# Transformer block pair: attention scores of the second layer issued before the maximum is subtracted, residual sums kept in PSUM, and a new order of work

### What is the reference?

```python
# layer 0: 16 heads of 64; layer 1: 16 heads of 8
h = layernorm(x, ln1_g, ln1_b)
x = x + attention(h, h, sa_wq, sa_wk, sa_wv, sa_wo, sa_bo)
h = layernorm(x, ln2_g, ln2_b)
x = x + attention(h, context, ca_wq, ca_wk, ca_wv, ca_wo, ca_bo)
h = layernorm(x, ln3_g, ln3_b)
# layer 0: a * gelu(gate) between the two products; layer 1: gelu(h @ w1.T + b1) @ w2.T + b2
x = x + feed_forward(h)

# attention
scores = einsum('bihd,bjhd->bhij', q, k) * d_head ** -0.5
out = einsum('bhij,bjhd->bihd', softmax(scores, axis=-1), v) @ wo + bo
```

### Which lines change?

In units 4 and 5 the scores with keys on the partitions become tasks of their own, F, that open the bank; E only adds the negated maximum of one block afterwards. In unit 4 the first F handles four blocks, whose banks hold no scores, and waits for no maximum; the last four blocks are in two groups of two. Unit 5 has four groups of two. The combination of unit 4's two partial maxima becomes a task M. In layer 1's attention a task r puts the residual into PSUM with a product by the identity, both halves of o add to the same bank, VectorE's adds are gone, the layer norm's statistics read PSUM, and ScalarE copies the sum to X (xc). Layer 0's down product starts from the residual in the same way. All four lists are new, and so is the division of the copies and normalizations between engines (ACT_COPIES from 17 to 16 entries, DVE_NORMS from 5 to 6). k50 and v50 move from between down01 and k41 to earlier places, and P40 from ahead of ln21 to behind down01.

```diff
 ORDER = {
     "pe": """
...
-        T31 ln20 T32 T33 gate00 up00 T34 T35 T36 down00 PV30 T37 ln30 o30 PV31 warm00 warm00 q40 o31 k40 warm00 P40 ln21
-        warm00 warm00 v40 gate01 up01 down01 k50 ln31 warm00 v50 k41 P41 warm00 v41 E40 E41 E42 E43 PV40 PV41 PV42 PV43
-        o40 o41 warm40 warm40 warm40 warm40 ln40 warm40 warm40 warm40 q50 warm40 P50 P51 E50 E51 E52 E53 PV50 PV51 PV52
-        PV53 o50 o51 warm50 warm50 ln50 warm50 warm50 warm50 up10 up11 down10
...
+        T14 T15 q21 P20 P21 T16 T17 PV10 PV11 P22 P23 T20 o10 o11 v10 T21 T22 k50 ln11 T23 T24 q30 T25 T26 q31 T27 P30
+        P31 PV20 PV21 P32 o20 o21 P33 T30 warm00 warm00 T31 ln20 T32 v50 gate00 T33 T34 up00 T35 T36 down00 T37 PV30
+        PV31 o30 o31 ln30 warm00 warm00 warm00 k40 ln21 warm00 q40 gate01 up01 warm00 down01 P40 ln31 warm00 warm00 k41
+        warm00 warm00 v41 v40 P41 F40 F41 E40 E41 E42 E43 F42 E44 E45 E46 E47 PV40 PV41 PV42 PV43 r40 o40 o41 warm40
+        warm40 warm40 warm40 warm40 ln40 warm40 warm40 warm40 q50 P50 warm40 P51 F50 E50 E51 F51 E52 E53 F52 E54 E55 F53
+        E56 E57 PV50 PV51 PV52 PV53 r50 o50 warm50 o51 warm50 warm50 ln50 warm50 warm50 up10 up11 down10
     """,
...
     "dve": """
...
+        stat21 ln30 z21 ln21 q40 up01 stat31 S40 z31 S41 ln31 S42 S43 v41 v40 S44 S45 S46 M41 M42 M40 S47 M43 V40 V41
+        stat40 z40 ln40 down01 q50 S50 S51 S52 S53 S54 S55 S56 S57 V50 V51 stat50 z50 ln50 down10
...
+SECOND = {4: ((0, 1, 2, 3), (4, 5), (6, 7)), 5: ((0, 1), (2, 3), (4, 5), (6, 7))}
...
-                    elif kind == "E":
...
+                    elif kind == "r":
+
+
+                        pe.wait_ge(exp_ready, nth(exp_ready, "X", u, 3))
+                        pe.wait_ge(x_bias, nth(x_bias, "z", u - 1, 0))
+                        mm(banks[BANK1["o", u, 0]][:, 0:D], ident, X[:, 0, :], start=True, stop=False)
+                    elif kind == "F":
                         cross = UNITS[u][1]
-                        pe.wait_ge(ident2_ready, 1)
-                        if (u, i) == (4, 1):
+                        blocks = SECOND[u][i]
+                        pe.wait_ge(q1_last, nth(q1_last, "q", u, 0))
+                        if (u, i) == (4, 0):
+
+                            pe.wait_ge(k1_ready, nth(k1_ready, "k", 4, 1))
                             for x in counts.last_sides:
                                 released(x)
...
+                        for n in blocks:
+                            if u == 4 and i:
+                                pe.wait_ge(part_max, nth(part_max, "S", 4, n))
+                            elif u == 5:
+                                pe.wait_ge(max_done, nth(max_done, "S", 5, n))
                         for tt in range(TT):
-                            for n in range(2):
-                                group, copy = heads[2 * n]
+                            for n in blocks:
+                                group, copy = n % 4, 2 * (n // 4)
                                 r = SLOT * group
...
+                                mm(score_bank_of(BLOCKS * u + n)[:, tt * S:(tt + 1) * S], k1[cross][r:r + SLOT, tt * P:(tt + 1) * P],
+                                   q1[r:r + SLOT, copy:copy + 2, :], start=(tt == 0), stop=False, tile_position=(r, 0))
+                    elif kind == "E":
+                        cross = UNITS[u][1]
+                        group, copy = i % 4, 2 * (i // 4)
+                        pe.wait_ge(ident2_ready, 1)
+                        pe.wait_ge(max_done, nth(max_done, "M", 4, group) if u == 4 else nth(max_done, "S", 5, i))
+                        b = score_bank_of(BLOCKS * u + i)[:, :].rearrange("p (t j c) -> p t j c", t=TT, j=2)
+                        for j in range(2):
+
+                            last = mm(b[:, :, j, :], neg_max1[:, cross, group, copy + j:copy + j + 1].to_broadcast([P, P]), ident2[:, :, :],
+                                      start=False, stop=(j == 1))
                         last.then_inc(shifted, 1)
...
+                        if u == 0:
+                            pe.wait_ge(x_bias, nth(x_bias, "z", 2, i))
+                            mm(b[:, 0:D], ident, X[:, i, :], start=True, stop=False)
...
+                    elif kind == "xc":
+                        act.wait_ge(stats_done, nth(stats_done, "stat", u, i))
+                        fn(X[:, i, :], bank_of(sum_of(u, i))[:, 0:D], ACT.Copy).then_inc(x_copied, 1)
...
+                        elif u < 3:
+                            dve.wait_ge(x_ready, nth(x_ready, "add", 2 * u - 2 + i, 1))
+                        else:
+                            dve.wait_ge(side_ready, nth(side_ready, *sum_of(u, i)))
+                        x_now = X[:, i, :] if u < 3 else bank_of(sum_of(u, i))[:, 0:D]
+                        nc.vector.bn_stats(stats[:, i, :], x_now).then_inc(stats_done, 1)
...
+                        if u >= 3:
+                            dve.wait_ge(x_copied, nth(x_copied, "xc", u, i))
...
+                    elif kind == "M":
+                        dve.wait_ge(part_max, nth(part_max, "S", 4, 4 + i))
+                        tt_op(neg_max1[:, 0, i, :], neg_max_part[:, 0, i, :], neg_max_part[:, 1, i, :], ALU.min).then_inc(max_done, 1)
```

More of the change, by code:

```diff
@@ L56 @@
     "pe": """
-        ln00 ln01 k00 q00 q01 k01 P00 q02 v03 k02 q03 P01 k11 k03 P02 T00 v00 v01 T01 v11 P03 P10 T02 T03 v10 v13 T04
-        v02 k10 T05 P11 P12 T06 T07 PV00 PV01 o00 o01 T10 P13 T11 T12 ln10 T13 q20 q21 T14 T15 k13 P20 P21 T16 T17 k12
-        PV10 PV11 o10 o11 P22 P23 T20 T21 ln11 v12 q30 T22 T23 q31 T24 T25 P30 P31 T26 T27 PV20 PV21 P32 o20 o21 P33 T30
-        T31 ln20 T32 T33 gate00 up00 T34 T35 T36 down00 PV30 T37 ln30 o30 PV31 warm00 warm00 q40 o31 k40 warm00 P40 ln21
-        warm00 warm00 v40 gate01 up01 down01 k50 ln31 warm00 v50 k41 P41 warm00 v41 E40 E41 E42 E43 PV40 PV41 PV42 PV43
@@ L62 @@
-        o40 o41 warm40 warm40 warm40 warm40 ln40 warm40 warm40 warm40 q50 warm40 P50 P51 E50 E51 E52 E53 PV50 PV51 PV52
-        PV53 o50 o51 warm50 warm50 ln50 warm50 warm50 warm50 up10 up11 down10
+        warm00 ln01 warm00 ln00 warm00 warm00 q00 k00 v00 v03 q03 P00 k01 q01 q02 k02 P01 k03 v01 P02 T00 T01 k11 v02
+        P03 T02 k12 T03 P10 PV00 T04 T05 k13 T06 T07 P11 P12 PV01 T10 T11 o00 o01 k10 T12 v11 T13 P13 ln10 v13 q20 v12
+        T14 T15 q21 P20 P21 T16 T17 PV10 PV11 P22 P23 T20 o10 o11 v10 T21 T22 k50 ln11 T23 T24 q30 T25 T26 q31 T27 P30
@@ L64 @@
     """,
     "act": """
[L66 to L69, removed]
@@ L70 @@
-        X56 X57 glu10 up10 up11
+        wsplit02 wsplit01 q00 wsplit03 k00 v00 v03 q03 k01 q01 S00 ctx10 q02 k02 S01 k03 v01 S02 S03 k11 S04 S05 v02 k12
+        S06 S07 S10 PV00 S11 k13 S12 S13 PV01 T10 T11 S14 k10 S15 v11 T13 v13 q20 S16 S17 T14 T15 v12 q21 T17 S20 S21
+        S22 S23 PV10 PV11 S24 S25 S26 T20 v10 T21 T22 k50 S27 q30 T25 q31 T26 T27 S30 S31 S32 PV20 PV21 S33 S34 S35 T30
+        S36 S37 gate00 T35 T36 xc30 T37 PV30 PV31 k40 gate01 xc31 k41 X40 X41 X42 X43 X44 X45 X46 X47 xc40 X50 X51 X52
@@ L71 @@
+        X53 X54 X55 X56 X57 xc50 glu10 up10 up11
     """,
     "dve": """
[L73 to L76, removed]
@@ L77 @@
-        N33 S35 add20 N34 add21 stat20 S36 z20 S37 ln20 N35 T32 N36 T33 T34 up00 T36 down00 N37 stat30 z30 ln30 add30
-        q40 add31 stat21 z21 ln21 S40 v40 S41 S42 up01 down01 stat31 z31 ln31 S43 v50 S44 S45 S46 v41 S47 V40 V41 add40
-        add41 stat40 z40 ln40 q50 S50 S51 S52 S53 S54 S55 S56 S57 V50 V51 add50 add51 stat50 z50 ln50 down10
+        stat01 stat00 z01 ln01 z00 ln00 hl00 wsplit01 q00 k00 q03 S00 S01 k01 q01 ctx10 q02 N00 k02 S02 N01 k03 down00
+        S03 S04 S05 N02 N03 T00 T01 k11 N04 S06 T02 N05 T03 S07 N06 S10 S11 k12 N07 T04 T05 N10 N11 T06 T07 S12 k13 S13
@@ new lines @@
+        S14 N12 S15 N13 add00 add01 N14 stat10 k10 z10 ln10 N15 T12 S16 S17 q20 N16 N17 S20 S21 q21 T16 S22 S23 N20 N21
+        N22 S24 S25 S26 N23 N24 add10 add11 stat11 z11 N25 S27 ln11 N26 T23 T24 N27 q30 S30 S31 q31 N30 S32 S33 N31 N32
+        S34 S35 add20 add21 stat20 S36 N33 N34 z20 S37 ln20 N35 N36 T31 T32 v50 N37 T33 T34 up00 stat30 add30 z30 add31
+        stat21 ln30 z21 ln21 q40 up01 stat31 S40 z31 S41 ln31 S42 S43 v41 v40 S44 S45 S46 M41 M42 M40 S47 M43 V40 V41
+        stat40 z40 ln40 down01 q50 S50 S51 S52 S53 S54 S55 S56 S57 V50 V51 stat50 z50 ln50 down10
@@ L80 @@
     """,
     "pool": """
-        stat00 stat01 wsplit02 wsplit03 wsplit10 id00 N01 wsplit11 N02 N03 N04 N05 N06 N07 N10 N11 z01 z00 N12 N13
-        stat10 N15 N16 N17 N21 N22 stat11 N23 N24 N25 N27 N30 N31 z11 z10 N32 N33 stat20 z20 N34 N35 N37 stat30 stat21
-        z21 stat31 z31 z30 stat40 z40 stat50 z50
+        stat01 stat00 wsplit02 wsplit03 wsplit10 wsplit11 N00 N01 N02 N03 N04 N05 N06 N07 N10 N11 z00 N13 stat10 z10 N15
+        N20 N21 N22 z01 N23 N24 stat11 N25 N26 N27 id00 N31 stat20 N33 N34 N35 N36 z20 N37 z11 stat30 z30 stat21 z21
@@ L85 @@
+        stat31 stat40 z40 z31 stat50 z50
     """,
@@ L99 @@
 ACT_COPIES = frozenset((
```

(66 more changed lines are left out.)

2 lines of the change are left out of this document (removed).

### What does the profiler show before the change?

How to read it: one execution, slowest core, us unless ns; L and a number is a source line. 1 busy time by engine, 2 the same in 40 slices (tenths; PEclk the granted TensorE clock), 3 DMA queues, 4 the chain that set the end, 5 groups by cost and what they waited for, 6 DMA issues and landing times.

```text
span 149.1 us, 3301 instructions; the slowest of 8 cores (140.0 to 149.1 us)
## 1 busy us (share of the span) xinstructions
PE 129.8 (87%) x1224; PEld 106.7 (72%) x1224; DVE 85.6 (57%) x226; ACT 77.4 (52%) x218; POOL 45.3 (30%) x62
## 2 busy tenths in 40 slices
PE   0399899999999999999999999569999966998483
PEld 0269585689989997999888879458666755666382
DVE  0656696959474939985899246644400274843620
ACT  3046889989569776986794321600232200068011
POOL 2406448563845025624961202020000002000110
PEclk9999999999999999999999999965555699999959
DMA  5899999200000000000000000000000000000000
GB/s 92 218 306 260 384 314 309 98 0 4 0 0 4 0 0 7 0 7 0 0 4 0 0 0 7 0 0 0 4 0 0 0 0 4 0 0 4 0 0 18
DMA packets 3567, 7.63 MB, mean 51 GB/s; under 512 B 416, under 2 KB 1600, under 8 KB 3424
## 3 DMA queue, kind: packets, MB, share of 16 engines
q1 hardware_dynamic: 3040, 6.59, 14.6%
q10 hardware_dynamic: 400, 0.44, 1.5%
q0 software_dynamic: 112, 0.39, 1.0%
HBM read 7.36 MB, written 0.07 MB: 50 GB/s over the span
## 4 chain that ended last, share of the span: by engine, by line
PE 65%; DVE 13%; POOL 6%; ACT 5%; DMA 4%; issue 4%; SPq 1%; DVEq 0%; ACTq 0%
PE bank L652 8%; PE bank L664 6%; PE bank L618 6%; PE bank L690 6%; PE bank L713 6%; PE bank L647 5%; DMA wqk_sa_f<-in_wqk_sa 4%; PE bank L725 4%; PE bank L577 3%; POOL probs L471 3%; PE bank L630 3%; PE bank L495 2%; ACT probs L777 2%; PE bank L735 2%; POOL rstd L444 2%
## 5 line engine op out<-in xcount | busy, mean ns | idle before, releaser
L471 POOL TENSOR_TENSOR probs<-probs,rd 128x512 f32<-128x512 f32 x27 | 27.7, 1041 | 29.3 <-DVE rd L898 29.3
L777 ACT ACTIVATE probs<-bank,neg_max 128x256 f32<-128x256 f32 x64 | 29.6, 479 | 3.8 <-DVE neg_max L894 3.7
L894 DVE TENSOR_REDUCE neg_max<-bank 128x2 f32<-128x512 f32 (+1 forms) x40 | 26.0, 682 | 3.9 <-PE bank L618 3.1
L797 ACT ACTIVATE probsT<-bank 128x512 f32<-128x512 f32 x16 | 8.7, 594 | 27.7 <-PE bank L652 27.7
L444 POOL TENSOR_TENSOR rstd<-ve,half_neg 128x1 f32<-128x1 f32 x10 | 5.5, 550 | 57.9 <-DVE ve L839 57.9
L664 PE MATMUL bank<-consts,probs 128*128 128x128 f32 x128 | 18.0, 277 | 0.5 <-DVE probsT L910 0.2
L664 PEld LDWEIGHTS bank<-consts,probs 128*128 128x128 f32 x128 | 14.1, 141 | 3.4 <-issue 2.1
L690 PE MATMUL bank<-probsT,v 128*64 128x128 f32 x256 | 15.1, 275 | 0.0
L690 PEld LDWEIGHTS bank<-probsT,v 128*64 128x64 f32 x256 | 13.9, 137 | 0.7 <-issue 0.3
L777 ACT ACTIVATION_READ_ACCUMULATOR probs<-bank,neg_max 128x1 f32 x64 | 13.5, 212 | 0.0
L713 PE MATMUL bank<-wo_s,o_un 128*128 128x128 f32 x80 | 11.2, 285 | 2.5 <-DVE o_un L923 2.5
(11 more groups left out here) (104 smaller groups left out, 246.4 us busy)
## 6 DMA issues: line engine op xcount, KB each, us to landing
wo_s<-in_wo SPq DMA_DIRECT2D x1, 1024.0 KB, 14.8
wqk_sa_f<-in_wqk_sa SPq DMA_DIRECT2D x3, 256.0 KB, 6.6
wv_sa_s<-in_wv_sa SPq DMA_DIRECT2D x1, 512.0 KB, 8.6
wq_ca_s<-in_wq_ca SPq DMA_DIRECT2D x1, 512.0 KB, 12.7
w_0s<-in_w SPq DMA_DIRECT2D x1, 512.0 KB, 15.9
wo_s<-in_wo SPq DMA_DIRECT2D x1, 512.0 KB, 10.8
w_1s<-in_w SPq DMA_DIRECT2D x2, 256.0 KB, 10.1
v<-in_wk_ca SPq DMA_DIRECT2D x1, 384.0 KB, 10.8
```

The costliest lines, as they stand in the source:

```text
L471: nc.gpsimd.tensor_tensor(probs[:, g % PROBS_SLOTS, :, :], probs[:, g % PROBS_SLOTS, :, :], rd[:, g % SLOTS, :].unsqueeze(2).to_broadcast( ...
L777: last = fn(probs[:, g % PROBS_SLOTS, j, :], score_bank_of(g)[:, j * S:(j + 1) * S], ACT.Exp, bias=neg_max[:, g % SLOTS, j:j + 1], accum_o ...
L797: fn(probsT[:, g % SLOTS, :, :].rearrange("p a b -> p (a b)"), score_bank_of(g)[:, :], ACT.Exp).then_inc(exp_ready, 1)
L894: nc.vector.tensor_reduce(minus, scores, AX.X, ALU.max, negate=True).then_inc(max_done, 1)
```

### How fast was the old version?

| | before |
|---|---|
| time, median of 3 runs | 151.13 us (150.58 to 151.17) |
| time of the profiled execution | 150.9 us |
| its span on the slowest core, core 0 | 149.1 us |
| spans of cores 0 to 7 | 149.1, 148.8, 141.5, 142.6, 146.9, 141.7, 140.3, 140.0 us |
| mean granted clock of cores 0 to 7 | 0.920, 0.920, 0.976, 0.976, 0.928, 0.976, 0.988, 0.988 |
| PE, DVE, ACT, POOL busy | 129.8, 85.6, 77.4, 45.3 us |

### What was predicted before the run?

It took TensorE's chain of products, broken by layer norms, and its granted clock as the bound; 0.6 + 0.3 + 0.9 + 0.7 = 2.5 us gave about 148.6 us. It predicted 148.4 us, range 142.0 to 150.8 us.

### Faster or slower?

The edit saved 6.4% of the run time.

The changed kernel took 141.33 us (median of 4 runs, 140.50 to 141.93), the kernel before 151.12 us: a ratio of 0.9356, with a 95% interval of 0.9298 to 0.9413. The profiled execution of the changed kernel took 140.5 us; its spans were 136.8 to 138.7 us, with mean granted clocks of 0.988 to 1.000 on all eight cores.

The account below looks back on a forecast made before the run.

Parts of the forecast that it names:

- with the low clock as long as before: Whole kernel: 2.5 us of work goes while the half-clock stretch lasts unchanged, giving about 148.6 us.
- likeliest case, 148.6 us: Whole kernel: the sum of 2.5 us saved, with the low clock kept as long as before.
- one way to lose it, the gap: P40 behind down01 partly fills the gap where the clock falls; most of 9.1 us would go, near 142 us; a quarter.
- the 2.5 us of work: Sum of v50 0.6, F40's stall 0.3, three adds 0.9 and layer 0's new order 0.7 us.
- the two-block groups of the cross attention save nothing: Unit 5's scores: the same 1.06 us a group, F50 waits for the second maximum, PV50 starts after the same products.
- 0.3 us for a stall: Unit 4's second scores: F40 needs no maximum, which takes away a stall of about 0.3 us.
- the eight microseconds of narrow products in one piece: Narrow score products could keep some core at 1.2 GHz longer, about 153 us; slower by over 0.5% had chance 0.10.
- v50, counted at 0.6 us: Between ln31 and k41: v50's 0.85 us leaves the path, 0.6 counted since k41 then waits for layer norm and S41.
- 0.7 us of gain: Layer 0: the new order, with o31 ahead of q40 and warm products, may give 0.7 us.
- The three adds, 0.9 us: Three VectorE adds of 0.30 us go, for 0.9 us; statistics follow the product directly, ScalarE's copy runs beside them.
- the 0.3 us: Apparently one of the three VectorE adds of 0.30 us each that the forecast took off the path.

### Why was the prediction wrong?

The main cause: the long stretch at half clock in the scores of unit 4, the self attention of layer 1, is gone. On core 0, the slowest before, TensorE's granted clock was 0.50 from 98 to 118 us; in the changed kernel no core's clock fell there. That is 7.2 of the 9.9 us which core 0 gained in these scores. Two parts of the change each take the stretch away when they are put into the kernel before alone:

- TensorE gets work in the idle gap of 1.85 us ahead of the layer norm that layer 1's self attention reads (ln31). Eight products that nothing reads, put there, gave 145.83 us against 151.40; the first self-attention scores (P40), moved there, gave 145.21 us.
- Four blocks of second scores are computed in one piece ahead of the maxima, and only two groups of two are left behind them. With this form of the scores alone, and the rest as before, the kernel took 143.93 us against 151.48 us. With the same tasks but the blocks in pairs, each pair followed by its shifts as before, it took 151.85 us against 151.19 us. So this gain comes with the grouping and not with the split of scores and maximum into two tasks.

**Where the time went.** Of the 11.1 us between core 0's spans (149.1 and 138.0), 9.9 lie between P41, the last first scores of unit 4, and the first transpose behind the values: 18.11 us before, 8.22 after. The kernel before with its gap filled, whose clock stayed at 1.00 there, took 10.90 us for the same stretch. So 10.90 - 8.22 = 2.7 us is work taken off the path, and 18.11 - 10.90 = 7.2 us is the clock. The rest of core 0: 0.7 us lost up to the down product of layer 0's feed-forward, 0.2 us gained from there to P41, 0.1 in the cross attention, 1.7 behind it; 0.4 to 0.5 of that last term is also seen on core 7 (11.37 and 10.92 us), and the rest goes with a second half-clock stretch near the end that core 0 had only before.

**The step that failed: "with the low clock as long as before".** The prediction's likeliest case, 148.6 us, kept the half-clock stretch and priced the change as work removed. It saw the stretch, its price (9.1 us between the slowest and fastest span) and one way to lose it, the gap, and gave that way a quarter. The time, 141.33 us, came out under the range's 142.0 us. That lower end took off the 9.1 us alone; together with the 2.5 us of work that the prediction counted as removed the same case would have come to 139.5 us, so the range had little room for it. The 142 us of that case lies near the measured time partly by luck, as it counted neither the form's effect on the clock nor most of the work that left the path. Two things bear on the clock, and the prediction had only the first:

- The gap starts the fall. With it filled by products that nothing reads the clock stayed at 1.00 on all eight cores from 96 to 116 us. With P40 in the changed kernel moved out of it, to behind the second keys, the clock fell on all eight cores and the time was 146.12 us. Most of that loss is not the clock's: on two cores whose clock still held, the way from the down product to P41 took 8.5 us instead of 5.85, as P40 and its maxima then stood on the path.
- The form of the scores sets how long the fall can last. With the gap open, the grouped form was back at full clock by 105 or 106 us on all cores (and by 110 us in the changed kernel with the gap opened), and P41 to the first transpose took 9.0 to 9.1 us. The paired form left four cores at 0.50 until 116 to 118 us, for 14.7 to 16.3 us; on three of them the clock had come back and fell again. Of this difference 1.6 us is work: on cores whose clock held, pairs took 9.73 us and the grouped form 8.1 to 8.2. The kernel before with one value product moved left all eight cores at 0.50 until 118 us or later.

From 108 to 116 us of those long stretches TensorE was busy 4.00 of 4 us. The same kernel does not do the same on all its cores: in the kernel before five of eight were back at full clock by 106 us in one execution. So the form decides whether the fall can last, and not that it does.

The Trainium skill, TensorE: Matmul & The Clock Gate, Part 1, says: "the default state is throttled, and activity releases the throttle". The fall in the gap agrees, with 2.07 us of products in 4 us. The return, if the profile's busy time is taken for activity, does not: 4.00 of 4 us busy and 0.50 granted, for more than 10 us. Here the measurement decides: full busy time did not bring the clock back. Whether it is the side-by-side use of four row groups right behind P41, or the shorter run of paired products and shifts that follows it, no run here separates.

**The scores of unit 4 had no term in the sum.** The prediction said that the two-block groups of the cross attention save nothing, at 1.06 us a group. That is right: they took 1.06 us before and after. For unit 4 it counted 0.3 us for a stall and feared the eight microseconds of narrow products in one piece as the way to a slower kernel. The stall did shrink by 0.3 us (maxima between P41 and the next products on the path: 1.75 us with the gap filled, 1.43 in the changed kernel). But the 16 products of the first four blocks took 1.07 us at full clock, as long as 8 alone (1.13 us), and lay under VectorE's maxima. Two groups are left on the path where there were four of 1.06 us. That is 2.1 of the 2.7 us. The Trainium skill, TensorE: Matmul & The Clock Gate, Part 3, says that products on different row groups of 32 run at the same time. The trace agrees: 24 products in 2.63 us, more than half of it at half clock, where 8 had taken 2.01 us. Writing those four blocks as two pairs in the same place changed nothing measurable (142.86 us, ratio 0.9496, interval 0.9332 to 0.9659).

**The gap-filling scores moved behind the down product.** Right as a mechanism, but not alone: added to the grouped form and nothing else, the move gave 145.39 us against 143.93 us for the form without it. Three of eight cores still fell at 99 to 101 us, and one of them had also fallen at 91 us, behind the gap that the move opened ahead of the feed-forward's layer norm. The changed kernel has three products that nothing reads in that place. How the last 2.6 us, from 143.93 to 141.33, divide between the filling, the residual in PSUM and the order of layer 0 was not measured. Part of them lies behind the cross attention, where with the grouped form alone six cores fell once more at 132 to 135 us and in the changed kernel one: from the first transpose there to the end it took 11.32 us on a core whose clock held and 12.63 on one whose clock fell.

**The small terms.** v50, counted at 0.6 us, did leave its place. It and k50, products that need the context alone, went into layer 0, where 0.7 us of gain had been put down to the new order; the down product starts 0.7 to 0.8 us later there on cores 0 and 7, and which edit delays it was not measured. The three adds, 0.9 us, are gone; of them about 0.4 us shows behind the cross attention (11.37 to 10.92 us on core 7). Behind unit 4 the 0.3 us is eaten by a product that nothing reads between the two halves of the cross attention's first scores, 0.42 us on the path. Ahead of P41 it is eaten by VectorE, which takes up a maximum just before the normalization: that starts at 98.00 us, 0.4 us after GpSimd's result for it, where it had started at once.

### What carries over to other kernels?

Look at the granted clock by stretch before pricing any work: on the slowest core 7 of 10 us were clock. A gap of about 2 us started the fall, but the work behind it decided whether it could last 20 us; a stretch that the profile shows 100% busy with small paired products can stay at 1.2 GHz to its end. Issue products that need no late result in one piece, on different row groups, while another engine finds that result, and check each kernel's cores one by one, since the slowest decides. When a run undoes one edit, separate what the clock cost from what the edit put on the path, on a core whose clock held.

### What did the runs show of the hardware that was not expected?

- The granted clock stayed at 0.50 from 104 to 116 us on core 0 of the kernel before, with TensorE busy 4.00 of 4 us in each window, in 32-row products two row groups at a time and shifts between them. On three cores of the run in pairs and two of the run with one value product moved it had come back and fell again at the start of the same kind of work (on one of them 0.99, then 0.56 at 4.00 of 4 us busy).
- 16 products on four row groups of 32 took 1.07 to 1.17 us, 8 on two took 1.13 us, both at full clock.
- The cores of one program differ in how long the fall lasts: 3.4, 6.8 or 20.5 us in the same execution of the kernel before, for spans of 140.0 to 149.1 us.
